# Programs laid out anew: twelve unconditional rounds, the usual end in a straight line, and the wide flag made inside the finish

## The chip, the cores and the metric

The kernel runs on the 8 cores of one Trainium2 chip. The cores do not talk to each other: each computes 512 of the 4096 output rows and reads for itself what it needs. The metric is the device time in microseconds of the slowest core.

## The reference

Two graph layers with a residual and a layer norm each. `adj` is a 4096 x 4096 matrix of 0 and 1, about one entry in a thousand set, with ones on the diagonal.

```python
def _L0_gnn_ref(x, adj, W, b):
    a = (adj == 1).astype(x.dtype)
    deg = jnp.sum(a, axis=1, keepdims=True)
    agg = jnp.einsum('ij,jf->if', a, x) / deg
    return agg @ W.T + b

def _L1_gnn_ref(h, adj, W, a):
    Wh = h @ W
    f1, f2 = Wh @ a[:128, 0], Wh @ a[128:, 0]
    e = jax.nn.leaky_relu(f1[:, None] + f2[None, :], negative_slope=0.2)
    e = jnp.where(adj > 0, e, -9e15)
    return jax.nn.elu(jax.nn.softmax(e, axis=1) @ Wh)

x = _layernorm(x + _L0_gnn_ref(x, adj, W0, b0), axis=-1)
x = _layernorm(x + _L1_gnn_ref(x, adj, W1, a1), axis=-1)
```

x is (4096, 128) in f32. The second layer of a core's 512 rows needs the first layer of those rows and of every node that has an edge to one of them.

## The kernel before

**Stages.** Each core reads the adjacency columns of its own rows, finds which other nodes they reach, and lists these nodes in chunks of 128. The number of chunks is only known on the device: VectorE writes it to the tile `chunks`, and each engine loads it into a register `n` (`chunk_count`). The loop over chunks follows. In round r POOL has gathered the records of chunk r (adjacency row, features) by two indirect DMAs (`gather`, five slots), VectorE makes fp8 zeros and ones of them (`binary`), TensorE turns them (`turn`) and multiplies them with the projected features (`aggregate`), and the later steps of earlier chunks ride along: the sums and the norm's moments on VectorE (`chain_sums`), the norm's scale on POOL (`chain`), the normalization on ScalarE (`chain_norm`), its transpose and projection on TensorE (`chain_turn`, `chain_project`), the attention's scores on VectorE (`scores`), their exponentials on ScalarE, the mask on POOL (`masked`), and the attention's sums on TensorE (`attend`). The four tiles of own rows have numbers 0 to 3, and chunk k is tile 4+k.

**The end.** With all chunks aggregated, rounds `count`, `count + 1`, ... of the same function work off the steps that are still due (`rest`). Then `finish` divides by the softmax's sum, applies the elu, adds the residual, normalizes and writes the output, half of it by a DMA that SP issues and half by one of ScalarE.

**The wide flag.** A second way to compute the attention, with a shift per row, is needed where the scores are large. VectorE reduces a bound (`far_parts`), TensorE turns it into one row (the transpose behind the loop), and VectorE makes the flag `is_wide` of it behind `finish`. Each of the five engines then waits for `wide_known`, loads the flag and jumps past the second way if it is 0, as it is for these inputs.

**The order of instructions.** No scheduler is in play: each engine's program is the order in which its block was written, with jumps where the code has `If`. Loop and end are built by `each_chunk`, once for each engine: for every k from 0 to 27 there is an `If(n > k)` around round k, the next `If` inside it, and an `Else` with the `rest(k)` for a count of k. The rounds therefore stand one behind the other, all 28 of them, and the 28 possible ends stand behind the last round, the one for 27 chunks first. A core with 12 chunks goes through twelve branches into the next instruction, jumps at the thirteenth over the rounds 12 to 27 and over the ends for larger counts, and at the end of its `rest(12)` jumps over the ends for 11 down to 0 to the code of `finish`. Behind that stands the second attention, which the last jump passes over.

Of the kernel before, what the change touches and what calls it, by code (L numbers as in the profile page):

```python
# [23 lines left out]
ALU = mybir.AluOpType  # L24
# [56 lines left out]
CAUGHT_UP = 6  # L81

# [10 lines left out]
def build(nc, xt, own_t, x_own, rec_first, rec_rest, w0t, b0, w1, w1t, a_cols, out):  # L93
    ctx = ExitStack()
    with ctx:
# [215 lines left out]

        def few(count):
            return count <= FIRST_CHUNK_SCORES

        def own_tiles(r, count):
# [4 lines left out]
            if few(count):  # L320
                return list(range(OT)) if r == FIRST_CHUNK_SCORES else []
            left = [c for c in range(OT) if c >= OWN_FRONTS or OWN_FRONT + c >= count]
            own_from = max(count, FIRST_CHUNK_SCORES + 2)
# [10 lines left out]
        def _(sp):  # L334
# [16 lines left out]

            write_out(0)
            sp.wait_ge(wide_known, 1)
            wide = sp.value_load(is_wide[0:1, 0:1], min_val=0, max_val=1)

            sp.wait_ge(out_landed, 32)
            with sp.If(wide > 0):
                write_out(1)
                sp.wait_ge(out_landed, 64)

        @block.gpsimd
        def _(pool):
# [76 lines left out]
            for k in range(EARLY, REC_SLOTS):  # L439
                with pool.If(n > k):  # L440
                    gather(k)

            def round_of(r, count):
# [14 lines left out]
            each_chunk(pool, n, round_of)  # L458
# [8 lines left out]
            last_scale(0)  # L467
            pool.wait_ge(wide_known, 1)
            with pool.If(pool.value_load(is_wide[0:1, 0:1], min_val=0, max_val=1) > 0):
                last_scale(1)  # L470

        @block.scalar
        def _(act):
# [101 lines left out]
            each_chunk(act, n, round_of)  # L575
# [24 lines left out]
            elu_exp(0)  # L600
            scale_end(0)
            act.wait_ge(wide_known, 1)
            with act.If(act.value_load(is_wide[0:1, 0:1], min_val=0, max_val=1) > 0):
# [14 lines left out]
                elu_exp(1)  # L618
                scale_end(1)
# [594 lines left out]
```

## Time and profile before

| | |
|---|---|
| time of three runs, us | 170.62 median (169.58 to 171.29) |
| span of the profiled execution, slowest of 8 cores (core 3) | 169.6 us |
| spans of the eight cores | 160.7 to 169.6 us |
| busy: PE, DVE, ACT, POOL | 119.0, 123.4, 63.9, 92.0 us |
| chain that ended last: DMA, PE, DVE, "issue" | 32%, 30%, 18%, 9% of the span |

The engines are PE (TensorE's matmul, with PEld for its weight loads), DVE (VectorE), ACT (ScalarE), POOL (GpSimd) and SP. A letter q behind one of these marks its sequencer, which runs the instructions that are no work of the engine: branches, semaphores, register loads, DMA issues. Time called "issue" is one in which an engine waited for nothing that the profile shows.

### The profile page before, as it was taken

How to read it: one execution, taken by the hardware profiler on the slowest of the kernel's cores; microseconds unless marked ns; L12 is line 12 of the kernel's file. 1: busy time of each engine (PE TensorE's matmuls, PEld its weight loads, DVE VectorE, ACT ScalarE, POOL GpSimd, SP SyncE). 2: the span in 40 equal slices, each digit the busy share in tenths (PEclk: the TensorE clock that was granted, in tenths of full speed). 3: DMA queues.
4: the chain of work that ended last, by engine and by line, in shares of the span. 5: the costliest groups of instructions: out<-in, count | busy, mean ns of one | idle time of the engine just before them, and what ended most of it. 6: DMA issues, size and time to landing. Idle time of an engine off the chain costs nothing.

```text
span 169.6 us, 2821 instructions; the slowest of 8 cores (160.7 to 169.6 us)
## 1 busy us (share of the span) xinstructions
PE 119.0 (70%) x903; PEld 101.1 (60%) x903; DVE 123.4 (73%) x279; ACT 63.9 (38%) x189; POOL 92.0 (54%) x132
## 2 busy tenths in 40 slices
PE   0391189968944977696689768749999999598000
PEld 0380189857833756474578546648999989486000
DVE  5324599799988967789659999992779784425760
ACT  2100299954000215254454706161534355343210
POOL 3000200008507796988978999999598685361020
PEclk9999557999995599999789996987999999999955
DMA  5899999993999999999999999999998000000011
GB/s 127 183 303 342 327 319 330 253 309 117 276 287 314 320 324 323 342 319 322 329 353 310 332 333 330 346 323 333 336 340 353 41 2 6 17 0 10 8 39 35
DMA packets 6370, 40.75 MB, mean 240 GB/s; under 512 B 832, under 2 KB 1600, under 8 KB 2240
## 3 DMA queue, kind: packets, MB, share of 16 engines
q0 software_dynamic: 3456, 29.10, 51.8%
q1 hardware_dynamic: 2016, 10.68, 20.8%
q10 hardware_dynamic: 864, 0.59, 1.2%
q8 instruction: 12, 0.20, 0.5%
q14 instruction: 22, 0.18, 0.4%
HBM read 40.11 MB, written 0.26 MB: 238 GB/s over the span
## 4 chain that ended last, share of the span: by engine, by line
DMA 32%; PE 30%; DVE 18%; issue 9%; POOL 6%; SPq 1%; ACT 1%; DVEq 0%; POOLq 0%
DMA early_rec<-rec_rest,index 15%; PE ps L729 11%; DMA arena<-rec_rest,index 9%; PE ps L747 8%; DMA arena<-xt 8%; PE ps L630 4%; DVE weights L925 3%; DVE own L872 3%; PE ps L641 2%; PE ps L715 2%; POOL weights L418 2%; POOL early_rec L391 2%; DVE reach L879 1%; PE ps L702 1%; DVE y L973 1%
## 5 line engine op out<-in xcount | busy, mean ns | idle before, releaser
L729 PE MATMUL ps<-xparts,a01t 128*128 128x257 f16 x384 | 53.4, 291 | 3.4 <-DVE a01t L1001 2.5
L729 PEld LDWEIGHTS ps<-xparts,a01t 128*128 128x128 fp8e5 x384 | 39.8, 105 | 11.4 <-issue 3.5
L1024 DVE SCALAR_TENSOR_TENSOR weights<-f_rows,f_more,f1a_rows 128x512 f32<-128x512 f32 (+1 forms) x17 | 12.5, 760 | 10.4 <-ACT f_more L525 7.5
L538 ACT ACTIVATE a01t<-ps 128x1024 int16<-128x1024 int16 x12 | 12.2, 1015 | 19.8 <-PE ps L715 19.8
L715 PE MATMUL ps<-ident,a 128*128 128x128 f32 x96 | 14.7, 288 | 7.1 <-DVE a L994 4.5
L630 PE MATMUL ps<-w0t_sb,arena 128*128 128x128 f32 x64 | 12.5, 380 | 9.9 <-DMA arena<-xt 7.0
L630 PEld LDWEIGHTS ps<-w0t_sb,arena 128*128 128x128 f32 x64 | 11.9, 289 | 10.4 <-issue 9.9
L715 PEld LDWEIGHTS ps<-ident,a 128*128 128x128 f32 x96 | 11.4, 147 | 8.7 <-DVE a L994 5.9
L747 PE MATMUL ps<-whs,weights 128*128 128x129 f32 x96 | 13.7, 293 | 3.7 <-POOL weights L418 3.7
L641 PE MATMUL ps<-xparts,own 128*128 128x257 f16 x128 | 15.1, 274 | 1.6 <-DVE own L872 1.6
L418 POOL TENSOR_TENSOR weights<-weights,mask 128x512 f32<-128x512 f32 (+1 forms) x12 | 14.0, 1174 | 3.4 <-ACT weights L546 3.4
L747 PEld LDWEIGHTS ps<-whs,weights 128*128 128x128 f32 x96 | 12.4, 203 | 4.4 <-POOL weights L418 4.3
L391 POOL DMA_INDIRECT early_rec<-rec_first,early_index x2 | 3.2, 1588 | 20.9 <-issue 20.9
L641 PEld LDWEIGHTS ps<-xparts,own 128*128 128x128 fp8e5 x128 | 12.2, 98 | 3.7 <-DVE own L872 2.0
L497 ACT ACTIVATE a<-arena 128x512 int8<-128x512 int32 x21 | 13.0, 627 | 3.1 <-DMA arena<-own_t 3.1
L399 POOL TENSOR_TENSOR vare<-moments,eps_col 128x1 f32<-128x1 f32 x16 | 8.5, 533 | 9.7 <-DVE moments L979 9.7
L403 POOL TENSOR_TENSOR rstd<-vare,minus_half 128x1 f32<-128x1 f32 x16 | 13.4, 838 | 0.0
L546 ACT ACTIVATE weights<-weights,f2a 128x512 f32<-128x512 f32 (+1 forms) x17 | 11.4, 691 | 5.1 <-DVE weights L1024 3.4
L1001 DVE TENSOR_SCALAR a01t<-ps 128x512 int32<-128x512 int32 x12 | 8.2, 686 | 6.2 <-PE ps L715 4.1
L401 POOL TENSOR_SCALAR neg_mean<-moments 128x1 f32<-128x1 f32 x16 | 12.5, 780 | 0.0
L391 POOL DMA_INDIRECT arena<-rec_first,index x6 | 7.7, 1286 | 8.7 <-DVE mask L952 6.8
L513 ACT ACTIVATE x<-y,offset,rstd 128x128 f32<-128x128 f32 x12 | 6.0, 497 | 14.6 <-POOL offset L406 14.6
(135 smaller groups left out, 228.1 us busy)
## 6 DMA issues: line engine op xcount, KB each, us to landing
arena<-own_t SPq DMA_DIRECT2D x8, 1024.0 KB, 17.1
arena<-xt SPq DMA_DIRECT2D x4, 512.0 KB, 10.6
x_own_sb<-x_own ACTq DMA_DIRECT2D x1, 256.0 KB, 13.8
out<-arena SPq DMA_DIRECT2D x1, 128.0 KB, 1.9
out<-arena ACTq DMA_DIRECT2D x1, 128.0 KB, 2.3
arena<-rec_first,index POOLq DMA_INDIRECT x6, 21.6
arena<-rec_rest,index POOLq DMA_INDIRECT x6, 22.9
w0t_sb<-w0t SPq DMA_DIRECT2D x1, 64.0 KB, 2.3
```

The lines of the kernel that those rows point to most:

```text
L391: pool.indirect_dma_start(rec_in(k)[:, 0:REC_FIRST], None, rec_first[:, :], where).then_inc(rec_landed[s], 16)
L401: nc.gpsimd.tensor_scalar(neg_mean[:, c % OT:c % OT + 1], moments[:, c % OT, 0:1], -1.0, None, ALU.mult)
L403: nc.gpsimd.tensor_tensor(rstd[:, c % OT:c % OT + 1], vare[:, c % OT:c % OT + 1], minus_half[:, 0:1], ALU.pow).then_inc(rstd_ready, 1)
L418: nc.gpsimd.tensor_tensor(prob_of(c)[:, cols], weight[:, c % 2, cols], mask[:, c, cols], ALU.mult).then_inc(prob_ready, 1)
L497: nc.scalar.activation(junk[:, b], own_in[:, i % IN_SLOTS, b], ACT.Relu, accum_out=reach[:, (q - 1) * NB + b:(q - 1) * NB + b + 1]).then_i ...
L538: nc.scalar.activation(a01t[:, k % 2, N // 8:N // 4].bitcast(I16), ps[:, 3, :].bitcast(I16), ACT.Copy).then_inc(copied_last, 1)
L630: mm = nc.tensor.matmul(ps[:, XW_BANK + q % XW_BANKS, b * F:(b + 1) * F], xt_sb[:, (q * NB + b) * P:(q * NB + b + 1) * P], w0t_sb[:], star ...
L641: mm = nc.tensor.matmul(ps[:, OWN_BANKS[c], 0:XW], own01[:, q * NB + b, c * P:(c + 1) * P].bitcast(F8), xparts[:, q * NB + b, :], start=(i ...
L715: mm = nc.tensor.transpose(ps[:, 2 + half, j * P:(j + 1) * P], words[:, j * P:(j + 1) * P], ident[:])
L729: mm = nc.tensor.matmul(ps[:, 4 + k % 2, 0:XW], a01t_tiles[:, k % 2, q, :, b], xparts[:, q * NB + b, :], start=(q == 0 and b == 0), stop=( ...
L747: mm = nc.tensor.matmul(att_ps(t), prob_of(c)[:, t * P:(t + 1) * P], whs[:, c, :], start=(c == first and t % ATT == 0), stop=(c == last), ...
L1024: nc.vector.scalar_tensor_tensor(score[:, c % 2, cols], f1_rows[:, cols], f2_more[:, c:c + 1], f1a_rows[:, cols], ALU.add, ALU.max).then_i ...
```

## The change

`each_chunk` is written anew. The first LEAST = 12 rounds stand without an `If`. One comparison then leads to the block `few`, for up to 12 chunks, which stands right behind it and holds `rest(12)`, `finish`, the load of the flag and a jump to `done`. Ahead of `finish` stands a branch hint: an instruction that names this jump as likely taken. Behind `few` follow the rounds 12 to 27 with their ends (`many`), their own copy of `finish`, the second attention (`wide`) and `done`. A core with fewer than 12 chunks now runs 12 rounds; the padding's entries in the mask are 0. POOL's gathers of chunks 2 to 11 lose their `If`. SP gets a hint as well. The two instructions that make `is_wide` move from behind `finish` into it, between the subtraction of the mean and the last scaling. `own_tiles` and TensorE's `round_of` lose cases for counts under 6. The diff, cut to this:

```diff
+LEAST = 12
-        def each_chunk(eng, n, round_of):
+        def each_chunk(eng, engine, n, round_of, finish, wide_or_not, wide_pass):
+            name = engine.name
             def rest(count):
-                for r in range(count, max(count + 7, FIRST_CHUNK_SCORES + 4)):
+                for r in range(count, count + 7):
                     round_of(r, count)
             def chunk(k):
-                with eng.If(n > k):
-                    round_of(k, NK)
-                    if k + 1 < NK:
+                round_of(k, NK)
+                if k + 1 < NK:
+                    with eng.If(n > k + 1):
                         chunk(k + 1)
-                    else:
-                        rest(NK)
-                with eng.Else():
-                    rest(k)
-
-            chunk(0)
+                    with eng.Else():
+                        rest(k + 1)
+                else:
+                    rest(NK)
+            for k in range(LEAST):
+                round_of(k, NK)
+            eng.br_cmp(n, LEAST + 1, f"few_{name}", f"many_{name}", "IS_LT")
+            with nc.body(f"few_{name}", valid_engines=[engine]):
+                rest(LEAST)
+                skip = eng.mark_branch_hint_location()
+                finish()
+                eng.br_cmp(wide_or_not(), 0, f"done_{name}", f"few_wide_{name}", "IS_EQ").branch_hint(skip)
+            with nc.body(f"few_wide_{name}", valid_engines=[engine]):
+                eng.br(f"wide_{name}")
+            with nc.body(f"many_{name}", valid_engines=[engine]):
+                chunk(LEAST)
+                finish()
+                eng.br_cmp(wide_or_not(), 0, f"done_{name}", f"wide_{name}", "IS_EQ")
+            with nc.body(f"wide_{name}", valid_engines=[engine]):
+                wide_pass()
+                eng.br(f"done_{name}")
+            nc.switch_bb(f"done_{name}")
...
             for k in range(EARLY, REC_SLOTS):
-                with pool.If(n > k):
-                    gather(k)
+                gather(k)
...
-                if r < count and r + REC_SLOTS < NK:
+                if r < count and r + REC_SLOTS < LEAST:
+                    gather(r + REC_SLOTS)
+                elif r < count and r + REC_SLOTS < NK:
                     with pool.If(n > r + REC_SLOTS):
                         gather(r + REC_SLOTS)
...
                             ALU.subtract).then_inc(centred, 1)
+                if done == 0:
+                    dve.wait_ge(far_turned, 1)
+                    nc.vector.tensor_reduce(f_top[:], f_far_ps, AX.X, ALU.max).then_inc(top_ready, 1)
+                    dve.wait_ge(top_ready, 1)
+                    nc.vector.tensor_scalar(is_wide[:], f_top[:], F_LIMIT, None, ALU.is_gt).then_inc(wide_known, 1)
                 dve.wait_ge(centred, (done + 1) * OT)
                 dve.wait_ge(rstd2_ready, done + 1)
...
-            finish(0)
-            dve.wait_ge(far_turned, 1)
-            nc.vector.tensor_reduce(f_top[:], f_far_ps, AX.X, ALU.max).then_inc(top_ready, 1)
-            dve.wait_ge(top_ready, 1)
-            nc.vector.tensor_scalar(is_wide[:], f_top[:], F_LIMIT, None, ALU.is_gt).then_inc(wide_known, 1)
-            dve.wait_ge(wide_known, 1)
...
+            each_chunk(dve, mybir.EngineType.DVE, n, round_of, lambda: finish(0), wide, wide_attention)
```

What this moves in VectorE's program is seen at two places. At the thirteenth branch there stood, in the kernel before, the end of round 11 (L975, L979), the branch, and then round 12 (`binary`); the code for a count of 12 began 476 rows further down:

```order
L975 BN_STATS stats<-y 128x6
L979 BN_AGGR moments<-stats 128x2
L297 COMPARE_AND_BRANCH
L988 TENSOR_SCALAR a<-arena 128x2048
L991 TENSOR_SCALAR mask<-arena,valid 128x512
```

Now that code, which begins with a score and the sums of the last chunk, stands behind the branch:

```order
L1006 BN_STATS stats<-y 128x6
L1010 BN_AGGR moments<-stats 128x2
L312 COMPARE_AND_BRANCH
L1055 SCALAR_TENSOR_TENSOR weights<-f_rows,f_more,f1a_rows 128x512
L997 RECIPROCAL inv_deg<-ps 128x1
L998 TENSOR_REDUCE agg<-ps 128x128
```

So a core with up to 12 chunks runs into its end without leaving the straight line. The same end of the rest, in VectorE's program before, closed with a jump over the ends of smaller counts to the finish, 241 rows away (L1024, L966 are the next end's first rows):

```order
L1012 SCALAR_TENSOR_TENSOR f_far<-f_ends 128x2
L1015 TENSOR_TENSOR f_far<-f_far 128x1
L1035 TENSOR_TENSOR weights<-weights,mask 128x256
L303 UNCONDITIONAL_BRANCH
L1024 SCALAR_TENSOR_TENSOR weights<-f_rows,f_more,f1a_rows 128x512
L966 RECIPROCAL inv_deg<-ps 128x1
```

Now the hint and the finish follow the rest (L1097 is the first instruction of `finish`), and the flag's two instructions (L1132, L1134) stand ahead of the last scaling (L1138); the jump past everything else is L317:

```order
L1066 TENSOR_TENSOR weights<-weights,mask 128x256
L315 BRANCH_PREFETCH_HINT
L1097 RECIPROCAL arena<-ps 128x2 x2
L1104 TENSOR_SCALAR arena<-ps,arena 128x128 x4
L1111 SCALAR_TENSOR_TENSOR arena<-arena 128x256 x2
L1116 SCALAR_TENSOR_TENSOR arena<-arena,x_own 128x256 x2
L1120 BN_STATS arena<-arena 128x6 x4
L1123 BN_AGGR arena<-arena 128x2 x4
L1128 TENSOR_SCALAR arena<-arena 128x128 x4
L1132 TENSOR_REDUCE f_top<-ps 1x1
L1134 TENSOR_SCALAR is_wide<-f_top 1x1
L1138 TENSOR_SCALAR arena<-arena 128x128 x2
```

The jump past the second attention stays a far one in both kernels (322 rows before, some 800 now, as the larger counts' rounds lie in between).

## Rows read from the trace of the kernel before

**Rows 1.** Spans of two cores, and their mean granted TensorE clock

```profile
core 3: 169.6 us, clock 0.894
core 5: 160.7 us, clock 0.907
```

**Rows 2.** Line L538 (once a round) on cores 3 and 5: count, durations, first and last start

```profile
L538 ACT ACTIVATE a01t<-ps x12: 1002/1024/1024, 55.4 to 140.9; 128x1024 int16<-128x1024 int16 x12
...
L538 ACT ACTIVATE a01t<-ps x11: 1001/1004/1025, 54.8 to 132.8; 128x1024 int16<-128x1024 int16 x11
```

**Rows 3.** Stretches of core 3: length, busy time by engine, granted clock, DMA share, GB/s

```profile
core 3: us, PE busy (x) PEld busy (x) DVE busy (x) ACT busy (x) POOL busy (x), PEclk, DMA share, GB/s
131.00:143.50 12.50, 12.50 (x115) 11.58 (x113) 9.25 (x20) 5.74 (x16) 8.79 (x14) 1.00 0.06 23
143.50:147.75 4.25, 2.17 (x20) 1.70 (x19) 2.10 (x7) 1.56 (x6) 1.31 (x4) 1.00 0.06 13
```

**Rows 4.** Branches by line: engine, count, duration in ns (min/median/max), first and last start

```profile
L297 PEldq COMPARE_BRANCH  x13: 65/65/4077, 49.7 to 143.5; - x13
L297 DVEq COMPARE_BRANCH  x13: 43/43/67, 50.4 to 142.4; - x13
...
L303 PEldq COMPARE_BRANCH  x1: 3672/3672/3672, 155.7 to 155.7; - x1
```

**Rows 5.** Timeline around the thirteenth branch: start, length, engine, line; in brackets idle before

```profile
143.71 1.96 PE L729 MATMUL ps<-xparts,a01t 128*128 128x257 f16 x16
...
143.98 0.17 ACT L525 ACTIVATE f_more<-ps 128x1 f32<-128x1 f32 x1
...
144.24 0.51 ACT L513 ACTIVATE x<-y,offset,rstd 128x128 f32<-128x128 f32 x1
145.46 0.75 DVE L1024 SCALAR_TENSOR_TENSOR weights<-f_rows,f_more,f1a_rows 128x512 f32<-128x512 f32 x1 [2.87 <-issue]
146.13 0.16 DVE L966 RECIPROCAL inv_deg<-ps 128x1 f32<-128x1 f32 x1
...
147.75 0.30 PE L696 MATMUL ps<-ident,x 128*128 128x128 f32 x1 [2.08 <-issue]
...
148.72 0.19 POOL L406 TENSOR_TENSOR offset<-neg_mean,rstd 128x1 f32<-128x1 f32 x1
...
149.01 2.84 PE L747 MATMUL ps<-whs,own 128*128 128x129 f32 x24
...
151.77 0.33 PE L696 MATMUL ps<-ident,x 128*128 128x128 f32 x1
```

**Rows 6.** Timeline where the rest ends and the finish begins

```profile
155.12 1.30 PE L747 MATMUL ps<-whs,weights 128*128 128x129 f32 x8 [0.38 <-POOL weights L418]
...
157.99 0.24 DVE L1067 RECIPROCAL arena<-ps 128x2 f32<-128x2 f32 x2 [2.34 <-issue]
```

**Rows 7.** Timeline of the finish's last steps and of the flag

```profile
162.02 0.91 DVE L1098 TENSOR_SCALAR arena<-arena 128x128 f32<-128x128 f32 x4
...
162.35 1.07 POOL L465 TENSOR_TENSOR arena<-arena,minus_half 128x4 f32<-128x4 f32 x1
...
163.52 0.48 DVE L1103 TENSOR_SCALAR arena<-arena 128x128 f32<-128x128 f32 x2 [0.59 <-POOL arena L465]
163.92 0.27 DVE L1108 TENSOR_REDUCE f_top<-ps 1x1 f32<-1x128 f32 x1
...
164.23 0.14 DVE L1110 TENSOR_SCALAR is_wide<-f_top 1x1 int32<-1x1 f32 x1
```

**Rows 8.** TensorE's last jump; each engine's drain at the program's end

```profile
L790 PEldq COMPARE_BRANCH  x1: 4191/4191/4191, 165.1 to 165.1; - x1
...
L95 SPq DRAIN  x1: 7/7/7, 166.6 to 166.6; - x1
L95 DVEq DRAIN  x1: 33/33/33, 168.8 to 168.8; - x1
L95 PEldq DRAIN  x1: 30/30/30, 169.3 to 169.3; - x1
```

More of the change, by code:

```diff
@@ L319, in own_tiles @@
                 return [c for c in range(OT) if r == OWN_FRONT + c and c < OWN_FRONTS]
-            if few(count):
-                return list(range(OT)) if r == FIRST_CHUNK_SCORES else []
             left = [c for c in range(OT) if c >= OWN_FRONTS or OWN_FRONT + c >= count]
-            own_from = max(count, FIRST_CHUNK_SCORES + 2)
+            own_from = count
             return left[0:3] if r == own_from else left[3:] if r == own_from + 1 else []
@@ L350, in write_out, with wide @@
                 sp.dma_start(out[:, 0:ATT * F], h[:, 0:ATT * F]).then_inc(out_landed, 16)
+            def wide():
+                sp.wait_ge(wide_known, 1)
+                return sp.value_load(is_wide[0:1, 0:1], min_val=0, max_val=1)
+            skip = sp.mark_branch_hint_location()
             write_out(0)
[L353 to L357, printed above, removed]
+            sp.br_cmp(wide(), 0, "done_SP", "wide_SP", "IS_EQ").branch_hint(skip)
+            with nc.body("wide_SP", valid_engines=[mybir.EngineType.SP]):
                 write_out(1)
                 sp.wait_ge(out_landed, 64)
+                sp.br("done_SP")
+            nc.switch_bb("done_SP")
+            sp.wait_ge(out_landed, 32)
         @block.gpsimd
@@ L439, in _ @@
             for k in range(EARLY, REC_SLOTS):
-                with pool.If(n > k):
-                    gather(k)
+                gather(k)
             def round_of(r, count):
@@ L465, in last_scale, with wide @@
                 nc.gpsimd.tensor_tensor(rstd2, vare2, minus_half[:], ALU.pow).then_inc(rstd2_ready, 1)
[L467 to L470, printed above, removed]
+            def wide():
+                pool.wait_ge(wide_known, 1)
+                return pool.value_load(is_wide[0:1, 0:1], min_val=0, max_val=1)
+            each_chunk(pool, mybir.EngineType.Pool, n, round_of, lambda: last_scale(0), wide, lambda: last_scale(1))
         @block.scalar
@@ L598, in scale_end, with wide, finish, wide_pass @@
                 act.dma_start(out[:, ATT * F:OT * F], h[:, ATT * F:OT * F]).then_inc(out_landed, 16)
[L600 to L603, printed above, removed]
+            def wide():
+                act.wait_ge(wide_known, 1)
+                return act.value_load(is_wide[0:1, 0:1], min_val=0, max_val=1)
+            def finish(done):
+                elu_exp(done)
+                scale_end(done)
+            def wide_pass():
                 act.wait_ge(rows_made, 1)
@@ L617, in _ @@
                         wide_exponentials(OT + k)
-                elu_exp(1)
-                scale_end(1)
+                finish(1)
+            each_chunk(act, mybir.EngineType.Activation, n, round_of, lambda: finish(0), wide, wide_pass)
         @block.tensor
@@ L754, in round_of @@
             def round_of(r, count):
-                first = 0 if few(count) else OT
+                first = OT
                 def attend_own():
@@ L784, in _, with turn_far, wide, wide_pass @@
             n = chunk_count(pe)
-            each_chunk(pe, n, round_of)
-            pe.wait_ge(far_ready, 2)
-            nc.tensor.transpose(f_far_ps, f_far[:, 2:3], ident[:]).then_inc(far_turned, 1)
-            pe.wait_ge(wide_known, 1)
-            with pe.If(pe.value_load(is_wide[0:1, 0:1], min_val=0, max_val=1) > 0):
+            def turn_far():
+                pe.wait_ge(far_ready, 2)
+                nc.tensor.transpose(f_far_ps, f_far[:, 2:3], ident[:]).then_inc(far_turned, 1)
+            def wide():
+                pe.wait_ge(wide_known, 1)
+                return pe.value_load(is_wide[0:1, 0:1], min_val=0, max_val=1)
+            def wide_pass():
                 pe.wait_ge(best_ready, 1)
```

11 lines of the change are left out of this document (4 added, 7 removed).

## The prediction

> **What bounds the kernel now.** I read the spans of the cores first. The slowest, core 3, takes 169.6 us; core 5 takes 160.7 [rows 1]. The line that runs once a round tells why they differ: 12 rounds on core 3, 11 on core 5 [rows 2]. The slowest core leaves the loop at its thirteenth branch.
>
> The table of stretches comes next. From 131.0 to 143.5 us TensorE is busy all of 12.50 us while the DMA engines are at a share of 0.06 [rows 3]: the gathers have landed, and the last rounds go at TensorE's pace, at the full granted clock. In the next 4.25 us, also at the full clock, TensorE is busy for 2.17 [rows 3]. That hole is what the change aims at, and two more of its kind follow.
>
> The branches by line show them. Twelve of the thirteen round branches take about 65 ns on TensorE and 43 on VectorE, but one on TensorE takes 4077 ns; the branch out of the rest takes 3672 ns [rows 4], and the last jump 4191 [rows 8]. On VectorE the record of a branch stays short (67 ns at most), and the time shows as idleness that ends by nothing in the profile: 2.87 us and 2.34 us [rows 5, 6]. In the kernel before the branches that stay in line are the cheap ones; the three that go far off are the dear ones. I read this as the loading of code.
>
> **Part by part: the seam behind round 11.** TensorE's last matmul of round 11 ends at 143.71 + 1.96 = 145.67, and it goes on at 147.75 with the transpose of a tile that was ready at 144.24 + 0.51 = 144.75 [rows 5]. So 2.08 us are lost to the jump alone. Now the code stands behind the branch. What could be late next is VectorE: its score at 145.46 could start when ScalarE's factor is there, at 143.98 + 0.17 = 144.15, 1.3 us sooner, and the sums at 146.13 cannot start before TensorE's 145.67 [rows 5]. The next seam of the chain is the transpose at 151.77 [rows 5], which needs those sums by way of POOL and ScalarE. TensorE comes to it through the own tiles' matmuls, 2.84 us from 149.01; all that moves up 2.08, to 149.77. The sums move up by 0.4 only; but what POOL makes of them was there at 148.72 + 0.19 = 148.91, would now be at 148.5, and ScalarE's step behind it takes 0.51 [rows 5]: 149.0, in time. Bounds: 1.3 us, if VectorE's score sets the pace (ScalarE has the exponential of a score ahead of that step), and 2.08. I take 2.0, near TensorE's own hole, as it is TensorE that waits.
>
> **The seam ahead of the finish.** TensorE's last attention matmuls end at 155.12 + 1.30 = 156.42; VectorE begins the finish at 157.99 after 2.34 us of idleness [rows 6], though it waits for nothing but these sums. Without the jump it begins at about 156.5, 1.5 us sooner. Half of the sums is complete before the last four of these eight matmuls, so VectorE's first reciprocal and ScalarE's first exponentials can run under them. Bounds: 1.5, and the whole idle 2.34. I take 1.7, near the first, since VectorE has only a small step to do early.
>
> **The last jump.** In the kernel before the flag is known at 164.23 + 0.14 = 164.37, TensorE's jump begins at 165.1 and lasts until 169.3, and its drain at 169.3 is the last of all. SP, which waits for the output to land, drains at 166.6; VectorE at 168.8 [rows 7, 8]. Where the hint loads the target under the finish, SP's 166.6 is the last: 169.3 - 166.6 = 2.7 us. Where the hint loads nothing, the jump still begins earlier, as the flag does (below): about 1.1 us remain. No trace here shows a hint at work; so the bounds are 1.1 and 2.7. I take 2.7: the hint stands some 8 us ahead of the jump (156.4 to 165.1), twice the longest load.
>
> A rule of the Trainium skill speaks against this ("Runtime: NRT & Kernel Launch", Instruction fetch mechanics): the prefetch is purely sequential, and a taken branch whose target is outside the two pages held forces a fetch before execution goes on. By it the hint would be of no use, and the sum would be 1.6 us less. The long branches of the trace agree with its second half; on hints no run here shows anything. It is the first rival below.
>
> **The flag in the finish.** The two instructions took from 163.92 to 164.37, 0.45 us. They now stand behind the subtractions, which end at 162.02 + 0.91 = 162.93, so they end at about 163.38. POOL's power, which the scaling waits for, ends at 162.35 + 1.07 = 163.42 [rows 7]. The scaling was idle for 0.59 us before it began, and the flag lies in that gap: nothing. Uncovered it would be 0.45. It also adds a wait for TensorE's transpose into VectorE's queue, with the scaling and half of the output behind it; that transpose follows the last attention matmul at 156.42, some 6 us ahead. The flag is known 164.37 - 163.38 = 1.0 us earlier against the rest of the finish.
>
> **The branches in the loop.** Twelve each of 43 to 65 ns [rows 4] are 0.5 to 0.8 us of sequencer time on an engine. They lie under the gathers at first, and then under TensorE's work, whose sequencer runs ahead: it was in the thirteenth branch at 143.5, two microseconds before the engine ran dry [rows 4, 5]. On the path stand only POOL's few in front of its first gathers, about 0.1 us. Bounds: 0 and 0.8; I take 0.1.
>
> The Trainium skill prices a compare-and-branch at about 108 ns ("Advanced Engine Details and Errata", Control Flow Timing). That would be 1.3 us for twelve, if none were hidden; the records here are 43 to 65 ns, and the measurement decides.
>
> **Core 5** now makes a round more, with a gather of its own. By the starts of the once-a-round line a round is (140.9 - 55.4) / 11 = 7.8 us [rows 2]: 160.7 + 7.8, less what all cores gain, stays below core 3.
>
> **Sum.** 2.0 + 1.7 + 2.7 + 0.1 = 6.5 us off the profiled 169.6, so 163.1. The median of the runs shown, 170.62, is 1.0 above that span; the same gain from it gives 164.1.
>
> **Rivals.** *The hint loads nothing.* The straight line saves its 3.7 us, but the last jump takes 4.19. Moved up by 1.0 with the flag, TensorE's drain comes at about 168.3 instead of 166.6 on the old scale: 1.6 us are given back, 165.7. For it: nothing in the trace shows a hint. Against it: the 8 us it has.
>
> *The hint loads in place of what comes next of the finish.* If the code of the finish is not all held yet, VectorE runs out of it and waits for a load in its midst, about as long as at the old seam (2.3 to 2.9 us [rows 5, 6]). That gives the 1.7 back and one more: 166.6. It needs the end of what is held to fall within the some 30 instructions of the finish, so it is possible, not likely.
>
> *The first seam stays*, as the comparison into `few` is a taken one even though the target is next. Then 2.0 come back: 166.1. Against it: a branch into the next instruction took 65 ns twelve times, on this engine [rows 4].
>
> *Slower.* The new wait inside the finish: VectorE stands at the flag until TensorE has transposed, and the last scaling and half of the output stand behind it. In the kernel before, TensorE's jump to the code of that transpose took 3.67 us [rows 4]. If such a load stays, and is longer than the cover of 162.93 - 156.42 = 6.5 us [rows 6, 7], the rest is paid. To be slower by 1%, 1.7 us, it must eat the gain of 6.5 too: 6.5 + 6.5 + 1.7 = 14.7 us behind the last matmul, three and a half of the longest loads seen (4.19). The time would be 172.3.
>
> **How the numbers follow.** A measurement of this kernel can tell about 1% from no change, which is 168.9 to 172.3. The forecast has 0.55; the hint without effect 0.18; a load inside the finish 0.08; the first seam unsaved 0.08; several of these together, which leaves little of the gain, 0.06; slower 0.05. All but the last two are faster by over 1%, and the low end of the two is split: faster 0.91, same 0.05, slower 0.04. The range starts at the sum of the upper bounds, 2.08 + 2.34 + 2.7 + 0.8 = 7.9 off the median, 162.7; its upper end takes in the three cheaper rivals, 166.8. It leaves out the last two cases, and some of the spread of the runs, which was 0.7 to 1.0 us to either side of the median.
>
> **What would show it.** Right: TensorE goes from round 11's last matmul into the transpose in under 0.2 us; no branch record over 0.3 us on it before the last; VectorE's first finish instruction within 0.1 us of the last matmul's end; the flag's two instructions ahead of the last scaling, whose wait still ends with POOL; TensorE's and VectorE's drains ahead of SP's. Wrong: a branch record of some 4 us on TensorE at the end (the hint), an idle stretch of over 2 us within VectorE's finish (the load), an idle stretch behind round 11, or a core other than those with twelve chunks as the slowest.

## The result, and the profile after

The changed kernel takes 166.41 us (median; 165.85 to 168.75), beside 171.1 for the kernel before on the same chip: a ratio of 0.974 (95% interval 0.969 to 0.979). It is faster by 2.6%, some 4.5 us, where 6.5 were forecast. The profiled execution is the longest of its five, but on all eight cores its stretches from round 11 to the end agree within half a microsecond, so core 5, the slowest, can be read for all.

Spans of the cores, and their granted clock (compare [rows 1]):

```profile
core 3: 161.3 us, clock 0.894
...
core 5: 166.9 us, clock 0.896
```

Core 5 now makes twelve rounds, and here it comes last. That is not the round alone: its last aggregate matmul ends at 147.36 us instead of 137.56, 9.8 us later, where the prediction has 7.8 for a round. Its first matmul waited for input until 10.04 us, 0.95 longer than in the kernel before (first two rows of the next fence). In `nohint` below, which makes the same rounds, core 5 ends round 11 at 141.87 us. Of the five executions it was the slowest core in two.

Timeline of core 5: start, length, engine, line, and in brackets the idle time before with what ended it; ahead of them the first matmul of core 5 in the kernel before, and then in the changed one; behind these the seam behind round 11, the seam ahead of the finish, and the finish's end (compare [rows 5 to 7]):

```profile
9.09 3.12 PE L630 MATMUL ps<-w0t_sb,arena 128*128 128x128 f32 x13 [9.09 <-DMA arena<-xt]
...
10.04 2.26 PE L655 MATMUL ps<-w0t_sb,arena 128*128 128x128 f32 x9 [10.04 <-DMA arena<-xt]
...
146.75 0.61 PE L754 MATMUL ps<-xparts,a01t 128*128 128x257 f16 x4
...
147.20 0.27 PE L721 MATMUL ps<-ident,x 128*128 128x128 f32 x1
...
154.81 1.30 PE L772 MATMUL ps<-whs,weights 128*128 128x129 f32 x8 [0.38 <-POOL weights L439]
...
155.56 0.17 DVE L1097 RECIPROCAL arena<-ps 128x2 f32<-128x2 f32 x1 [0.22 <-PE ps L772]
...
156.15 0.17 DVE L1097 RECIPROCAL arena<-ps 128x2 f32<-128x2 f32 x1 [0.41 <-PE ps L772]
...
160.36 1.07 POOL L484 TENSOR_TENSOR arena<-arena,minus_half 128x4 f32<-128x4 f32 x1
160.87 0.27 DVE L1132 TENSOR_REDUCE f_top<-ps 1x1 f32<-1x128 f32 x1
161.17 0.14 DVE L1134 TENSOR_SCALAR is_wide<-f_top 1x1 int32<-1x1 f32 x1
...
161.53 0.48 DVE L1138 TENSOR_SCALAR arena<-arena 128x128 f32<-128x128 f32 x2 [0.22 <-POOL arena L484]
```

Both seams are gone. The last aggregate matmuls end at 146.75 + 0.61 = 147.36, and the transpose starts 0.16 us ahead of that end (matmuls that follow each other overlap by as much in this trace), where it had started 2.08 us behind it. VectorE's second reciprocal begins 0.04 us behind the last attention matmul (156.11), and its first one 0.55 ahead of that end. The flag's two instructions end at 161.31, ahead of POOL's power at 161.43, for which the last scaling still waits.

Branches, announcements and drains of core 5 by line: engine, operation, count, duration in ns (min/median/max), first and last start (compare [rows 4, 8]):

```profile
L312 PEldq COMPARE_BRANCH  x1: 92/92/92, 145.2 to 145.2; - x1
...
L315 PEldq BRANCH_PREFETCH_HINT  x1: 55/55/55, 155.4 to 155.4; - x1
...
L317 POOLq COMPARE_BRANCH  x1: 70/70/70, 161.9 to 161.9; - x1
L317 PEldq COMPARE_BRANCH  x1: 4555/4555/4555, 162.0 to 162.0; - x1
...
L96 POOLq DRAIN  x1: 2065/2065/2065, 164.6 to 164.6; - x1
L96 DVEq DRAIN  x1: 17/17/17, 165.8 to 165.8; - x1
L96 ACTq DRAIN  x1: 45/45/45, 166.0 to 166.0; - x1
L96 PEldq DRAIN  x1: 28/28/28, 166.6 to 166.6; - x1
L96 SPq DRAIN  x1: 7/7/7, 166.7 to 166.7; - x1
```

The announcement is made (L315), and the last branch (L317) takes TensorE 4555 ns all the same, no less than before. Three things end together here: TensorE's jump at 166.6, POOL's drain at 164.6 + 2.065 = 166.7, and SP, which waits for the output, at 166.7. Over the eight cores POOL's drain ends last on five, level with SP on core 5, and ScalarE's on two. In the kernel before (core 3) POOL's drain was over at 165.2 + 2.03 = 167.2, 2.1 us ahead of TensorE's:

```profile
L95 POOLq DRAIN  x1: 2031/2031/2031, 165.2 to 165.2; - x1
```

The difference is a stall. In the kernel before POOL had only a short jump at its end, and its drain began 0.17 us behind the start of that branch on every core; in the changed kernel its last jump passes the further rounds, and the drain begins 2.65 to 3.05 us behind it. For ScalarE the same stretch was 0.44 to 0.45 us and is 2.78 to 3.95.

DMA of core 5 in two stretches, 146.95 to 162.5 us (no packet in it) and 161.9 to 167.0: packets by queue (q8 and q14 carry code), and the output's two halves with the time from issue to landing:

```profile
DMA packets 0, 0.00 MB, mean 0 GB/s; under 512 B 0, under 2 KB 0, under 8 KB 0
...
q14 instruction: 6, 0.05, 3.5%
q8 instruction: 1, 0.02, 1.5%
...
out<-arena SPq DMA_DIRECT2D x1, 128.0 KB, 1.9
out<-arena ACTq DMA_DIRECT2D x1, 128.0 KB, 4.3
```

Behind the announcement no code is loaded; seven packets come once the engines branch. They now run beside the output, the later half of which takes 4.3 us to land. On core 3 of the kernel before it took 2.3, and the loads began only as it landed.

The end of the program, cut in four, in us; each number is the median of eight cores, worked out from the starts and ends in the trace (start and end of the same instructions as in the timeline above):

| stretch | before | after | forecast gain | gain |
|---|---|---|---|---|
| last aggregate matmul to last attention matmul | 10.73 | 8.75 | 2.0 | 1.98 |
| to the second reciprocal | 1.80 | 0.04 | 1.7 | 1.76 |
| to the end of the last scaling (normalised) | 5.93 | 5.87 | 0 | 0.06 |
| to the end of the program | 5.29 | 5.14 | 2.7 | 0.15 |

What is missing is missing in the last stretch. The experiments are about it; "end" below is this stretch, as the median of eight cores.

### The profile page after: what moved, and what is told of

It is laid out like the page before. It is cut to its first block, busy times and chain, and to the rows that moved or that the text cites. A ratio compares the mean times of both kernels' runs of the same rounds, so it can differ in the third digit from the quotient of the medians.

```text
span 166.9 us, 2765 instructions; the slowest of 8 cores (161.3 to 166.9 us)
## 1 busy us (share of the span) xinstructions
PE 119.7 (72%) x903; PEld 101.9 (61%) x903; DVE 123.5 (74%) x279; ACT 63.6 (38%) x189; POOL 92.8 (56%) x132
## 4 chain that ended last, share of the span: by engine, by line
POOL 30%; PE 29%; DVE 15%; issue 11%; DMA 10%; ACT 1%; SPq 1%; DVEq 0%; POOLq 0%; ACTq 0%
PE ps L754 10%; DMA arena<-xt 10%; PE ps L772 8%; POOL xb L467 4%; POOL arena L412 4%; PE ps L655 4%; POOL arena L413 4%; POOL rstd L424 3%; POOL early_rec L412 3%; DVE weights L956 3%; DVE own L903 3%; POOL neg_mean L422 3%; POOL weights L439 2%; PE ps L666 2%; PE ps L740 2%
## 5 line engine op out<-in xcount | busy, mean ns | idle before, releaser
L655 PE MATMUL ps<-w0t_sb,arena 128*128 128x128 f32 x64 | 13.0, 397 | 12.9 <-DMA arena<-xt 10.0
L655 PEld LDWEIGHTS ps<-w0t_sb,arena 128*128 128x128 f32 x64 | 12.7, 308 | 13.1 <-issue 13.1
L1055 DVE SCALAR_TENSOR_TENSOR weights<-f_rows,f_more,f1a_rows 128x512 f32<-128x512 f32 (+1 forms) x17 | 13.2, 802 | 7.8 <-ACT f_more L545 7.8
L412 POOL DMA_INDIRECT arena<-rec_first,index x6 | 9.5, 1576 | 8.5 <-DVE mask L983 6.7
L868 DVE TENSOR_REDUCE x_top<-arena 128x1 f32<-128x1024 f32 x4 | 4.9, 1220 | 10.4 <-DMA arena<-xt 10.4
L420 POOL TENSOR_TENSOR vare<-moments,eps_col 128x1 f32<-128x1 f32 x16 | 7.6, 476 | 8.5 <-DVE moments L1010 8.5
```

Of the source, the lines that this page charges most:

```text
L412: pool.indirect_dma_start(rec_in(k)[:, 0:REC_FIRST], None, rec_first[:, :], where).then_inc(rec_landed[s], 16)
L655: mm = nc.tensor.matmul(ps[:, XW_BANK + q % XW_BANKS, b * F:(b + 1) * F], xt_sb[:, (q * NB + b) * P:(q * NB + b + 1) * P], w0t_sb[:], star ...
L1055: nc.vector.scalar_tensor_tensor(score[:, c % 2, cols], f1_rows[:, cols], f2_more[:, c:c + 1], f1a_rows[:, cols], ALU.add, ALU.max).then_i ...
```

## The experiments

All kernels here are timed against the kernel before.

| kernel | median us | ratio (95% interval) | end, us |
|---|---|---|---|
| before | 169.66 to 171.1 | | 5.29 |
| changed | 166.41 | 0.974 (0.969 to 0.979) | 5.14 |
| nohint | 166.83 | 0.979 (0.974 to 0.983) | 5.25 |
| lateflag | 168.19 | 0.986 (0.982 to 0.990) | 6.59 |
| flagonly | 169.92 | 0.996 (0.992 to 1.000) | 4.49 |
| near | 164.08 | 0.961 (0.956 to 0.966) | 2.54 |
| farfinish | 167.75 | 0.990 (0.985 to 0.995) | 4.42 |
| nearlate | 165.70 | 0.974 (0.968 to 0.979) | 3.33 |
| near_notpool | 167.29 | 0.985 (0.980 to 0.991) | 5.06 |
| near_notpe | 166.07 | 0.980 (0.974 to 0.985) | 4.46 |
| earlyhint | 166.73 | 0.985 (0.977 to 0.993) | 5.29 |
| hintmid | 166.14 | 0.972 (0.959 to 0.985) | 5.14 |
| hint8 | 165.74 | 0.970 (0.956 to 0.983) | 4.92 |
| hint48 | 166.25 | 0.977 (0.973 to 0.982) | 4.70 |

Differences of some tenths in the medians are not to be read: in one execution, cores with the same number of rounds reach the end of their last round at times that lie 2 to 6 us apart, and `hintmid` and `hint8` have two executions each. The end is the sharper measure.

### nohint: without the announcement

```diff
-                skip = eng.mark_branch_hint_location()
                 finish()
-                eng.br_cmp(wide_or_not(), 0, f"done_{name}", f"few_wide_{name}", "IS_EQ").branch_hint(skip)
+                eng.br_cmp(wide_or_not(), 0, f"done_{name}", f"few_wide_{name}", "IS_EQ")
```

> The changed kernel without the marks from which the last branch is announced (no BranchPrefetchHint on any engine), all else as it is. Theory A (the announcement loads nothing, every engine pays its last jump in full): same time as the changed kernel, 166.4 us give or take 0.4; PE's last jump again 4.1 to 4.6 us. Theory B (the announcement does save a part of the jump, and the jump over further code would have cost more without it): the last jump longer than 4.6 us on PE, and 0.5 to 2 us slower than the changed kernel, 167 to 168.5.

SP's announcement is left out too. 166.83 us, and an end of 5.25 against 5.14; TensorE's last branch takes 3.6 to 4.7 us: theory A. Where the change puts it, the announcement gains nothing.

### lateflag and flagonly: the flag by itself

`flagonly` is the kernel before with the flag's instructions in the finish, as the change has them:

```diff
+                if done == 0:
+                    dve.wait_ge(far_turned, 1)
+                    nc.vector.tensor_reduce(f_top[:], f_far_ps, AX.X, ALU.max).then_inc(top_ready, 1)
+                    dve.wait_ge(top_ready, 1)
+                    nc.vector.tensor_scalar(is_wide[:], f_top[:], F_LIMIT, None, ALU.is_gt).then_inc(wide_known, 1)
                 dve.wait_ge(centred, (done + 1) * OT)
                 dve.wait_ge(rstd2_ready, done + 1)
```

`lateflag` is the changed kernel with these five lines moved behind the last scaling (`then_inc(normed, 1)`).

> The changed kernel with the flag's two VectorE instructions behind the normalisation again, where the kernel before had them. Theory A (with the early flag the engines jump while the output lands, and the code that they load holds the output back, so that both end together at about 4.6 us behind the normalisation): the output lands 2.6 us behind the normalisation again, the jumps begin 0.3 to 0.5 later and end 5.2 behind it: 0.2 to 0.5 us slower than the changed kernel, 166.6 to 166.9. Theory B (the flag in the finish delays the normalisation): 0.3 to 0.5 us faster, 166.0. If the output held back by the loads were what sets the end, it would also be faster.

> The kernel before with only the flag moved into the finish; rounds, ends and jumps as before. Theory A (the flag is hidden in the finish, the jumps begin some 0.3 to 0.5 us earlier and end as much earlier, where the output is not held back): 0.2 to 0.4 us faster than before, 170.7 to 170.9, ratio 0.998. Theory B (as the jumps now begin with the output's transfer, the output lands later, 4 us behind the normalisation instead of 2.6, and nothing is won): same as before within 0.1 us.

`lateflag` is slower than the changed kernel by 1.8 us in the median and by 1.45 at the end, where theory A allowed 0.5. Its drains on core 5, whose scaling ends at 159.05 (instructions by line, columns as above):

```profile
L96 SPq DRAIN  x1: 7/7/7, 161.4 to 161.4; - x1
...
L96 POOLq DRAIN  x1: 2065/2065/2065, 163.4 to 163.4; - x1
L96 PEldq DRAIN  x1: 28/28/28, 164.1 to 164.1; - x1
```

And the output's later half on the same core, from its DMA issues:

```profile
out<-arena ACTq DMA_DIRECT2D x1, 128.0 KB, 2.0
```

The part on the output held: it lands in 2.0 us again, and SP is done 2.3 behind the scaling. The part on TensorE held too (5.1 behind it). What I had not counted is POOL. Its branch waits for the flag, its jump now stalls, and its DRAIN of 2.07 us follows: 163.4 + 2.07 = 165.4, and the program ends at 165.7.

`flagonly` gains 0.6 us in the median (the interval touches 1.000) and 5.29 - 4.49 = 0.8 at the end, more than theory A's 0.2 to 0.4. So the early flag alone is worth more at the end than the whole change gained there (0.15). Theory B was right on the output: with the jumps and their loads moved into its time, its later half takes 3.3 to 4.4 us to land instead of 1.9 to 2.3 in the kernel before. But TensorE's jump had ended later than the output, and ends earlier now.

### near: the rare blocks out of the way

The blocks of further rounds and of the second attention are laid ahead of the usual ones. Each engine jumps over them near its program's start, while it waits for its first input, and the last branch goes to the next instruction.

```diff
+        def go_on(eng):
+
+            eng.br(f"main_{eng.engine.name}")
+            nc.switch_bb(f"main_{eng.engine.name}")
...
             nc.gpsimd.memset(eps_col[:], EPS).then_inc(norm_consts, 1)
+            go_on(pool)
...
+        if name == f"main_{engine}":
+            order += blocks[names.index(f"few_wide_{engine}"):names.index(f"done_{engine}")]
+        if b not in order:
+            order.append(b)
+    nc.main_func.blocks = order
```

`go_on` stands likewise at TensorE's first instruction, behind ScalarE's first activation and behind VectorE's conversions of the constants.

> The changed kernel with the rare blocks (further rounds, second attention) laid ahead of the usual ones in memory, reached by a jump near the start of each engine's program while it waits for its first input, so that the last branch goes to the instruction behind it. Theory A (what is left behind the normalisation is the load of the jump's target, and the output alone needs 2.6 us there): normalisation to end falls from 5.1 to 2.7 us, 2.2 to 2.5 us faster than the changed kernel, 163.9 to 164.2, ratio to before 0.960; no instruction packets in the last 4 us. Theory B (the last jump lies beside the output and the closing of the program, which take as long by themselves): same as the changed kernel, 166.4. If the jump at the start costs time, the first matmul of PE begins later than 9.9 us and the gain is less by as much.

164.08 us, 2.3 less than the changed kernel: theory A, and the best of all kernels here. The far jump has not gone, it has moved to where it is covered: at the program's start TensorE's takes 3.4 to 4.3 us and is through by 5.2 us, and the first matmuls begin at 6.1 to 8.3 us on the eight cores (6.6 to 10.0 in the changed kernel). The end is 2.53 to 2.55 on seven cores. On core 2 it is 4.03. TensorE's jump at the start and the drains, core 1:

```profile
L653 PEldq COMPARE_BRANCH  x1: 3487/3487/3487, 0.9 to 0.9; - x1
...
L96 POOLq DRAIN  x1: 2037/2037/2037, 158.9 to 158.9; - x1
L96 PEldq DRAIN  x1: 8/8/8, 159.1 to 159.1; - x1
...
L96 SPq DRAIN  x1: 7/7/7, 161.2 to 161.2; - x1
```

DMA from 156 to 162 us, code packets and the output's later half, of core 1 and then of core 2:

```profile
q14 instruction: 1, 0.01, 0.4%
...
out<-arena ACTq DMA_DIRECT2D x1, 128.0 KB, 2.0
...
q8 instruction: 1, 0.02, 1.6%
q14 instruction: 1, 0.01, 0.4%
...
out<-arena ACTq DMA_DIRECT2D x1, 128.0 KB, 3.5
```

The one core with one more code packet beside its output is the one whose output lands 1.5 us later.

### farfinish: the first part alone

```diff
                 rest(LEAST)
-                skip = eng.mark_branch_hint_location()
-                finish()
-                eng.br_cmp(wide_or_not(), 0, f"done_{name}", f"few_wide_{name}", "IS_EQ").branch_hint(skip)
+                eng.br(f"end_{name}")
...
+            with nc.body(f"end_{name}", valid_engines=[engine]):
+                finish()
+                eng.br_cmp(wide_or_not(), 0, f"done_{name}", f"wide_{name}", "IS_EQ")
```

> The changed kernel with its first part alone: twelve unconditional rounds and the rest behind them in a straight line, but the finish in a block of its own behind the further rounds, reached by a jump; no announcement of the last branch on the four engines; the flag stays in the finish. Theory A (each seam costs its engines' jump by itself): the gap behind the last aggregate matmul stays 0.06 us, the stretch from the last attention matmul to the second reciprocal goes back from 0.04 to 1.7 to 1.9, and the last jump, which now passes the second attention alone, ends 4.2 to 4.8 us behind the normalisation as in the kernel with the flag alone moved: 1.2 us slower than the changed kernel, 167.6 (167.2 to 168.0). Theory B (the finish's code was waited for in part anyway, or the first seam's time comes back here): 166.4 or above 168.3.

167.75 us, theory A. There is no gap behind round 11 (the transpose starts 0.16 us ahead of the last aggregate's end, as in the changed kernel), the stretch ahead of the second reciprocal is 1.83 again (medians of eight cores, as in the table above), and the end 4.42, near that of `flagonly`. VectorE on core 2, idle in front of the finish, in the timeline:

```profile
155.34 0.24 DVE L1095 RECIPROCAL arena<-ps 128x2 f32<-128x2 f32 x2 [2.71 <-issue]
```

So the seams add up: each is paid by itself. And the second straightening, worth 1.8 in front of the finish, costs 0.7 at the end. Here POOL's drain begins 0.17 us behind its last branch and ScalarE's 0.47, as in the kernel before; in the changed kernel, where that branch passes the further rounds and their finish too, both stall. What POOL's stall is worth by itself, `near_notpool` below shows.

### nearlate, near_notpool, near_notpe: who ends last

`nearlate` is `near` with the late flag. The other two leave the rare blocks in place on one engine (`go_on` left out on POOL, on TensorE).

> The rare blocks laid ahead, as in the kernel of 164.08 us, and the flag behind the normalisation as in the kernel before. Theory A (what ends last behind a late flag is GpSimd: its branch waits for the flag, and its DRAIN of 2.06 us comes behind the branch): normalisation to end 3.2 us instead of 2.54, 164.7 us. Theory B (the output's landing ends last in either case, so the early flag is worth nothing without loads to start): 164.1. Theory C (the early flag is worth the 1.8 us here too that it was worth in the changed kernel): 165.8.

> The rare blocks laid ahead on TensorE, VectorE and ScalarE, but left between the finish and the end on GpSimd. Theory A (GpSimd's own stall of 2.7 us at its last branch, with its DRAIN of 2.06 us behind, ends as late as the rest): normalisation to end 4.8 to 5.1 us, 166.3 us, as slow as the changed kernel although three of four engines have no load. Theory B (GpSimd's stall was long because the other engines loaded at the same time): its stall 1.4 to 2 us, normalisation to end 3.6 to 4.2, 165.1 to 165.7 us. Theory C (GpSimd doesn't matter): 164.1.

> The rare blocks laid ahead on GpSimd, VectorE and ScalarE, but left between the finish and the end on TensorE. Theory A (TensorE's load of 4.1 to 4.6 us costs the same by itself): normalisation to end 4.7 us, 166.2 us. Theory B (the load was slow because four engines loaded at once, beside the output): its last jump 2.0 to 2.5 us, which the output's landing hides, 164.1 to 164.4 us.

`nearlate`: the end is 3.33 on all cores (3.32 to 3.34), where theory A said 3.2: POOL, 161.9 + 2.04 = 163.9 on core 6, whose span is 164.2. The median is 165.7, 0.8 more than that accounts for; on that core round 11 already ended late (146.36), and why the front took longer stays open.

POOL alone left far, drains on core 0 (span 165.8); the branch it comes from began at 160.4:

```profile
L96 PEldq DRAIN  x1: 8/8/8, 160.7 to 160.7; - x1
...
L96 POOLq DRAIN  x1: 2100/2100/2100, 163.5 to 163.5; - x1
L96 SPq DRAIN  x1: 7/7/7, 163.6 to 163.6; - x1
```

Theory A: POOL's stall of 3.0 us and its drain make the end 5.06, as long as in the changed kernel, though three engines have no load. The stall is no shorter for loading alone (2.58 to 3.04 us on the eight cores, 2.65 to 3.05 in the changed kernel), so B falls.

TensorE alone left far, core 1, its last branch and the last drain, and then the output's later half:

```profile
L317 PEldq COMPARE_BRANCH  x1: 4300/4300/4300, 159.9 to 159.9; - x1
...
L96 SPq DRAIN  x1: 7/7/7, 164.5 to 164.5; - x1
```

```profile
out<-arena ACTq DMA_DIRECT2D x1, 128.0 KB, 4.3
```

Theory A, 4.46 as the median (TensorE's last branch takes 3.2 to 4.4 us on the eight cores). One engine's load is enough to hold both its own end and the output: while the output's later half takes 3.2 to 4.3 us to land, one 16 KB packet of code runs on q8 and one of 8 KB on q14; the second of these `near` has as well, at the same time. So three causes lie one over the other, and taking away one or two gives little; `near` takes away all.

### earlyhint, hintmid, hint8, hint48: can an announcement work at all?

Only its place is moved: ahead of the rest (`earlyhint`), ahead of the fourth of the rest's seven rounds (`hintmid`), ahead of the ninth unconditional round (`hint8`), and there again but with POOL's ahead of the fifth (`hint48`).

`earlyhint`, and below it `hint48`:

```diff
             with nc.body(f"few_{name}", valid_engines=[engine]):
+                skip = eng.mark_branch_hint_location()
                 rest(LEAST)
-                skip = eng.mark_branch_hint_location()
                 finish()
```

```diff
             for k in range(LEAST):
+                if k == (4 if name == "Pool" else 8):
+                    skip = eng.mark_branch_hint_location()
                 round_of(k, NK)
```

> The changed kernel with the four engines' announcement of the last branch moved ahead of the rest rounds, some 10 us earlier. Theory A (the announcement starts no load, however early): no instruction packets between it and the branch, the last jump of TensorE 4.1 to 4.6 us, the same time as the changed kernel, 166.4 us give or take 0.5. Theory B (it stood too late, or its target was pushed out by the finish's own code): instruction packets right behind it, the last jump under 1 us, normalisation to end 2.6 us, 164.1 us. Theory C (it loads the target, and that displaces code which the finish then loads again): a gap of 1 to 2 us in the rest rounds or the finish, and 166 to 168 us.

> The changed kernel with the announcement of the last branch ahead of the fourth of the seven rest rounds, between the place that did nothing (behind the rest) and the one that freed TensorE (ahead of it). Theory A (what counts is that the announcement comes before the engine's last load of straight-on code): TensorE freed if its code packet of the rest is still to come, else not; with no code packets after 146 us in the changed kernel, not freed. Theory B (any announcement 6 us or more ahead works on TensorE): freed, its last jump under 0.5 us. Time near 166.4 us in both, from GpSimd.

> The changed kernel with the announcement of the last branch ahead of the ninth of the twelve unconditional rounds, on the four engines. Ahead of the rest rounds it freed TensorE's last branch (387 ns, one code packet 2.7 us behind it) and no other engine's. Theory A (an announcement loads its target only where the engine's own code loads leave it a place, and what it loaded is kept until the branch): TensorE's last jump under 0.5 us again, the other three as before or freed as well. Theory B (what it loads is pushed out by the code loads of the four rounds and the rest): TensorE's last jump 4 us again. In both the time stays near 166.4 us as long as GpSimd's last branch and its DRAIN behind end 5.1 us behind the normalisation; 164 us if GpSimd, VectorE and ScalarE are freed.

> The changed kernel with the announcement of the last branch far ahead: before the ninth unconditional round on TensorE, VectorE and ScalarE, where it freed all three, and before the fifth on GpSimd, on which the trace of the run before showed no announcement. Layout as in the changed kernel. Theory A (announced far enough ahead, each engine's target is loaded and kept; only GpSimd's stall and DRAIN still held the end): GpSimd's last branch goes on within 0.5 us, no code packets between the branch and the end of the output, which lands 2.3 us behind the normalisation; normalisation to end 2.6 us, 164.1 us, the same as with the rare blocks laid ahead. Theory B (on GpSimd the target is not kept over eight rounds, or not loaded at all): its stall 2.7 us again, normalisation to end 4.8 to 5.3, 165.7 to 166.4 us.

None of the theories for `earlyhint` held whole: it frees TensorE alone, and the time stays. `hintmid` frees TensorE again (theory B). On its core 0, the announcement and the branch, and then the one packet of any kind between 145 and 156 us (on the eight cores it starts 1.0 to 1.7 us behind the announcement):

```profile
L316 PEldq BRANCH_PREFETCH_HINT  x1: 55/55/55, 148.3 to 148.3; - x1
...
L319 PEldq COMPARE_BRANCH  x1: 475/475/475, 157.9 to 157.9; - x1
```

```profile
q8 instruction: 1, 0.02, 0.8%
```

`hint8` frees VectorE and ScalarE as well; its trace shows no announcement on POOL, whose stall stays. `hint48` frees all four. Core 5, whose scaling ends at 159.64, and below it its DMA from 158 to 165 us:

```profile
L312 POOLq BRANCH_PREFETCH_HINT  x1: 51/51/51, 86.6 to 86.6; - x1
...
L318 PEldq COMPARE_BRANCH  x1: 415/415/415, 159.6 to 159.6; - x1
...
L96 POOLq DRAIN  x1: 2080/2080/2080, 160.1 to 160.1; - x1
...
L96 SPq DRAIN  x1: 7/7/7, 164.2 to 164.2; - x1
```

```profile
q14 instruction: 3, 0.02, 1.8%
q8 instruction: 1, 0.02, 1.2%
...
out<-arena ACTq DMA_DIRECT2D x1, 128.0 KB, 4.3
```

No engine stalls, and yet the end is 4.70: theory A was right on the branches and wrong on the time. Four code packets still run behind the branches, and the output lands 4.3 us behind its issue. I read them as the code that follows the target, loaded once the target is entered; no run took these loads away and left the rest. What ends last is now the output alone. Which packet brought POOL's target is not seen either: between its announcement and its branch, core 5 has four packets on q14, as the changed kernel has in the same rounds without an announcement there.

What sets how far ahead is enough? Instructions in the trace between announcement and last branch, on core 5:

| engine | too near | far enough |
|---|---|---|
| TensorE | 11 (6.6 us; one exception below) | 54, 164, 643 |
| VectorE | 31, 55 (17.9 us) | 126 |
| ScalarE | 13, 35 (17.4 us) | 87 |
| POOL | 6, 15 (15.9 us) | 105 |

No one time fits all engines: 17.9 us were too few on VectorE, where 9.7 did on TensorE. No one number of instructions does either: 55 were too few on VectorE, where 54 did on TensorE. Within one engine more instructions always came with more time here, so the runs do not tell the two apart. And the limit is not sharp. In `lateflag` TensorE's announcement stands 11 instructions and 7.7 to 7.9 us ahead; on seven cores its last branch took 3.5 to 4.1 us, and on core 2, whose announcement and branch follow, 0.48, with a code packet on q8 1.0 us behind the announcement:

```profile
L315 PEldq BRANCH_PREFETCH_HINT  x1: 55/55/55, 152.1 to 152.1; - x1
...
L317 PEldq COMPARE_BRANCH  x1: 480/480/480, 159.8 to 159.8; - x1
```

What decides whether an announcement loads is open.

## Why the prediction was right, and where not

**The seam behind round 11**: 1.98 us, 2.0 forecast, near TensorE's own hole, as taken. `farfinish`, which undoes the second seam alone of the two, keeps it.

**The seam ahead of the finish**: 1.76, 1.7 forecast. The first reciprocal does run under the last matmuls.

**The flag in the finish** costs nothing; the scaling waits for POOL as said, with 0.1 us to spare between flag and power. It does not wait for TensorE's transpose, which on core 5 ends at 156.2 us, 4.7 ahead of the flag's first instruction, so the slower rival fell. Nor did the finish lengthen (5.87), so no code was missing in it; and the branch into `few` took TensorE 92 ns, so the first seam did not stay. These rivals fell as argued. Two of the rivals' sums were a little off: 168.3 - 166.6 is 1.7 given back, not 1.6, which makes the first 165.8, and 1.7 and one more make the second 166.8, not 166.6.

**The last jump** is the step that failed: "the hint loads the target under the finish", 2.7 us, of which 0.15 came. The argument was time: "some 8 us ahead of the jump", and "twice the longest load". In the changed kernel the announcement stood 6.6 us ahead on TensorE (155.4 to 162.0), longer than any load seen, and on no core was anything loaded; in `hintmid`, 9.7 us and 54 instructions ahead, it was. The first rival, the hint without effect, is what happened. By the rule cited for it, that a taken branch outside the two pages held forces a fetch (the Trainium skill, "Runtime: NRT & Kernel Launch", Instruction fetch mechanics), the trace agrees: 4555 ns. That loading is purely sequential the runs don't bear out: in `hintmid` a packet came behind an announcement, with no branch near; there the measurement decides.

The price of 2.7 was right, the means was not: in `near`, where nothing is loaded for the last branch, the end is 2.75 us shorter than in the kernel before, and the median is the 164.1 of the forecast. That 166.41 lies inside the stated range is no merit of this step: the two seams came as forecast, and the upper end, 166.8, was drawn to take in the rivals.

The first rival's price, 165.7, was itself 0.7 below the median, and this for a reason of its own: it counted on 1.1 us from the earlier flag, and 0.15 came. `flagonly` shows that the early flag is worth 0.8 at the end where POOL and ScalarE do not stall at their last branch. In the changed kernel these two stall as well, POOL with its drain behind, which alone makes an end of 5.06 (`near_notpool`); the prediction had no term for either. The loads also meet the output. And the sum let SP be done at normalisation + 2.6 whatever the others load; on core 5 it is 4.7 (161.53 + 0.48 to 166.7).

**Core 5** did not stay below the others, and the prediction had named a slowest core outside those with twelve chunks as a sign of being wrong; it is now one of the cores that can come last.

**The branches in the loop** (0.1) are too small for these runs; of the 4.5 us, the four stretches explain 3.95, and the rest lies ahead of round 11's end, where the cores' spread is larger than it.

## What to carry to other kernels

A jump to code that is not held cost about 2 us at each seam here and up to 4.6 at the end, and straightening one place only pays in full if no other jump gets a longer way for it: lay rare blocks ahead of the usual path and jump over them where every engine still waits for input. Count for each engine what comes behind its last branch (here a drain of about 2 us on GpSimd), and what its code loads run beside. Where several engines end together, take all their causes away at once, or the time will not move.

## What was unexpected in the hardware

- Code loads slow other transfers: the output's later half lands in 2.0 us without them (`near`, `lateflag`), in 3.5 beside a single additional 16 KB packet (`near`, core 2), in 4.3 beside four (`hint48`) or seven (the changed kernel). Their number is not what counts: one 16 KB packet of TensorE's code, with one of 8 KB on the other queue, makes it 3.2 to 4.3 (`near_notpe`); where GpSimd alone loads, in packets of 8 KB, it is 2.3 to 2.7 (`near_notpool`).
- GpSimd's DRAIN at the program's end takes 1.87 to 2.12 us in these runs, and starts only when its branch is through.
- A branch announcement can load its target: in `hintmid` a code packet runs 1.0 to 1.7 us behind TensorE's, and the branch 9.7 us later takes 0.48 us. Nearer to its branch it mostly passes without a trace. In `hint48` GpSimd's branch, announced over 70 us ahead, goes on without a stall.
